# Causal attention with eight sequences on one core: one PSUM bank moved from projections to query scores

**Profiler page.** The page is one execution under the profiler, slowest core; times in us unless marked ns, Lnnn a source line. Parts: engine busy times, 40 slices in busy tenths (PEclk is TensorE's granted clock), DMA queues, the critical chain, the costliest instruction groups (busy, mean ns, idle before and its releaser), DMA issues. The chain is left out here.

```text
span 2334.5 us, 41875 instructions
## 1 busy us (share of the span) xinstructions
PE 2143.8 (92%) x13788; PEld 1749.8 (75%) x13789; DVE 1132.4 (49%) x3298; ACT 974.9 (42%) x1907; POOL 661.7 (28%) x889
## 2 busy tenths in 40 slices
PE   7997888779999889999999699889999999999998
PEld 5664455458999656666666477789899999999997
DVE  4543777755433477777765255254222222222245
ACT  2221555333444345555555223311455555555310
POOL 1111777752601234444422122127000000000063
PEclk9997999879999979999998799799999999999999
DMA  9940000123222332222221100155111111111043
GB/s 312 386 154 1 1 1 32 44 75 114 71 68 87 88 92 92 92 92 92 92 75 38 57 4 4 53 198 174 37 32 36 34 34 36 31 36 31 28 116 100
DMA packets 153119, 183.46 MB, mean 79 GB/s; under 512 B 27602, under 2 KB 121362, under 8 KB 152850
## 3 DMA queue, kind: packets, MB, share of 16 engines
q1 hardware_dynamic: 137730, 145.34, 19.3%
q0 software_dynamic: 12288, 33.57, 4.7%
q10 hardware_dynamic: 2960, 2.75, 0.5%
HBM read 73.34 MB, written 74.19 MB: 63 GB/s over the span
## 5 line engine op out<-in xcount | busy, mean ns | idle before, releaser
L2549 DVE CUSTOM_DVE_ANT_0 a_s_ps<-a_s_ps,a_causal 128x512 f32<-128x512 f32 (+3 forms) x512 | 241.7, 511 | 119.3 <-PE a_s_ps L2339 117.6
L2472 ACT ACTIVATE a_prob<-a_st_ps 128x512 f32<-128x512 f32 (+1 forms) x384 | 197.1, 526 | 201.1 <-PE a_st_ps L2355 195.5
L1995 PE MATMUL e_up_ps<-e_xT,e_ring 128*128 128x128 f32 x2272 | 276.7, 275 | 0.0
L1995 PEld LDWEIGHTS e_up_ps<-e_xT,e_ring 128*128 128x128 f32 x2272 | 270.6, 192 | 3.7
L1947 POOL DMA_INDIRECT e_wgu<-slots_y,slot x64 | 61.0, 952 | 620.7 <-DMA slots_y<-e_y 576.4
L2030 ACT ACTIVATE e_hT<-e_up_ps 128x512 f32<-128x512 f32 x103 | 61.5, 597 | 370.6 <-PE e_y_ps L2005 363.1
L2025 ACT ACTIVATE e_ring<-e_wgu 128x512 f32 (+2 forms) x355 | 180.9, 531 | 77.5 <-PE e_up_ps L1995 75.8
L2005 PE MATMUL e_y_ps<-e_wd,e_hT 128*128 x852 | 195.7, 379 | 0.0
L2355 PE MATMUL a_st_ps<-rf_qs,a_ks 128*128 128x512 f32 (+3 forms) x512 | 178.8, 392 | 5.3 <-DMA rf_qs<-a_m_lo 3.7
L2263 POOL TENSOR_SCALAR_AFFINE_SELECT a_prob<-a_prob 128x256 f32<-128x256 f32 x256 | 98.3, 409 | 286.4 <-ACT a_prob L2472 286.2
L2057 DVE COPY e_xT<-e_xt_ps 128x256 f32<-128x256 f32 x103 | 43.7, 425 | 279.6 <-PE e_xt_ps L1963 279.2
(11 more groups left out here) (453 smaller groups left out, 4039.4 us busy)
## 6 DMA issues: line engine op xcount, KB each, us to landing
slots_x<-zero_row SPq DMA_DIRECT2D x4, 8448.0 KB, 50.0
e_xin<-slots_x SPq DMA_DIRECT2D x142, 128.0 KB, 2.0
rf_qs<-late_w SPq DMA_DIRECT2D x128, 128.0 KB, 2.4
a_ks<-late_w SPq DMA_DIRECT2D x120, 128.0 KB, 2.3
slots_x<-e_y SPq DMA_DIRECT2D x71, 128.0 KB, 1.7
slots_y<-e_y SPq DMA_DIRECT2D x71, 128.0 KB, 1.7
e_wgu<-in_L_ffn_wg SPq DMA_DIRECT2D x8, 688.0 KB, 9.7
e_wgu<-in_L_ffn_wu SPq DMA_DIRECT2D x8, 688.0 KB, 10.9
```

The lines of the kernel that those rows point to most:

```text
L1995: last = pe.matmul(up_ps[:, j, bank, (first + n) * P:(first + n + 1) * P], weights, xT[:, j, k * P:(k + 1) * P], start=k == 0, stop=k == K ...
L2472: act.activation(prob[:, n % 2, u // 3, (u % 3) * BANK:(u % 3) * BANK + cols], st_ps[:, u % 2, 0:cols], ACT.Exp).then_inc(exp_done, 1)
L2549: last = dve.tensor_tensor_reduce(s_ps[:, u % 2, off:off + cols], s_ps[:, u % 2, off:off + cols], causal[:, S - cols:], 1.0, -3.0e38, ALU. ...
```

**Starting point.**

| what | value |
|---|---|
| time, median of 3 | 2336.68 us (2332.88 to 2337.11) |
| profiled execution, its own time | 2336.21 us |
| its span | 2334.5 us |
| mean granted TensorE clock | 0.954 of full speed |
| L2339, first scores by query to last, the stretch that the change acts in | 816.5 to 1270.3 us |
| TensorE busy, whole span (PE) | 92% |
| VectorE busy, whole span (DVE) | 49% |
| ScalarE busy, whole span (ACT) | 42% |
| ScalarE exponential of a unit (L2472), x384 | 526 ns mean |
| VectorE maxima pieces (L2549), x512 | 511 ns mean |

**Task.**

```python
def _L1_attn_ref(x, W_kqv, b_kqv, W_proj, b_proj, slopes):
    kqv = x @ W_kqv + b_kqv
    k, q, v = jnp.split(kqv, 3, axis=-1)      # each (b, s, 16 heads, 16)
    attn = jnp.einsum('bqhd,bkhd->bhqk', q, k) * (1.0 / jnp.sqrt(jnp.float32(D)))
    rel = (j - i).astype(jnp.float32)
    bias = slopes[:, None, None] * jnp.tril(rel)
    bias = jnp.where(j > i, NEG_INF, bias)
    attn = jax.nn.softmax(attn + bias[None], axis=-1)
    y = jnp.einsum('bhqk,bkhd->bqhd', attn, v).reshape(b, s, e)
    return y @ W_proj + b_proj

    x = x + _L1_attn_ref(_layernorm(x, axis=-1), L1_attn_W_kqv, ...)
```

**Patch.** s_ps gets three banks and work one. A unit of scores by query then waits for the maxima of three units before, where it was two. Turning rows, keeping columns, turning heads and keeping heads are each cut in two halves of one bank, in slots of their own; several of the projections move to other slots. For the first sequence queries, keys and values are projected into idle score banks, and at the end the last sequence's heads and outputs too. On the queue of SyncE the transfers that spread groups 0 and 1 of the next sequence are issued behind the maxima of the third group (group 2) of this one.

```diff
+    FREED_AT = {1: (0, 1), 2: (2,)}
...
-    VALUES_AT, KEEP_VALUES_AT = {0: 0, 1: 1, 2: 2, 4: 3}, {6: 0, 7: 1}
-    ROWS_AT, TURN_ROWS_AT, KEEP_ROWS_AT = {1: 0, 3: 1, 4: 2, 5: 3}, 9, 9
-    QK_AT, HIGH_QK_AT, LOW_QK_AT = {11: 0, 13: 1, 34: 2, 37: 3}, {12: 0, 14: 1, 35: 2, 38: 3}, {13: 0, 15: 1, 36: 2, 39: 3}
-    TURN_HEADS_AT, KEEP_HEADS_AT, PROJECT_AT, ADD_AT = 20, 20, {22: 0, 24: 1, 26: 2, 29: 3}, {26: 0, 31: 1}
+    VALUES_AT, KEEP_VALUES_AT = {2: 0, 4: 1, 7: 2, 8: 3}, {6: 0, 9: 1}
+    ROWS_AT, TURN_ROWS_AT, KEEP_ROWS_AT = {1: 0, 3: 1, 4: 2, 5: 3}, {10: 0, 12: 1}, {10: 0, 12: 1}
+    QK_AT, HIGH_QK_AT, LOW_QK_AT = {14: 0, 17: 1, 34: 2, 37: 3}, {14: 0, 17: 1, 34: 2, 37: 3}, {15: 0, 18: 1, 35: 2, 38: 3}
+    TURN_HEADS_AT, KEEP_HEADS_AT, PROJECT_AT, ADD_AT = {20: 0, 22: 1}, {20: 0, 22: 1}, {24: 0, 25: 1, 28: 2, 29: 3}, {26: 0, 30: 1}
...
-        work = ps("work", [P, 2, BANK])
-        s_ps, st_ps = ps("s_ps", [P, 2, BANK]), ps("st_ps", [P, 2, BANK])
+        work = ps("work", [P, BANK])
+        s_ps, st_ps = ps("s_ps", [P, 3, BANK]), ps("st_ps", [P, 2, BANK])
+        qk_bank = lambda b, i: (work[:, :], s_ps[:, 2, :], work[:, :], st_ps[:, 0, :])[i] if b == 0 else work[:, :]
+        v_bank = lambda b, i: s_ps[:, i, :] if b == 0 else work[:, :]
+        heads_bank = lambda b, k: s_ps[:, k, :] if b == B - 1 else work[:, :]
+        out_bank = lambda b, i: (s_ps[:, 2, :], work[:, :])[i] if b == B - 1 else work[:, :]
...
-                    if b + 1 < B and gr < G - 1:
-                        spread_group(b + 1, gr)
+                    if b + 1 < B and gr in FREED_AT:
+                        for early in FREED_AT[gr]:
+                            spread_group(b + 1, early)
...
             def project_v(b, t):
-                if t % 2 == 0:
-                    pe.wait_ge(qk_lo, (4 * b + 3 if b else 1) + t // 2)
+                if b and t == 0:
+                    pe.wait_ge(qk_lo, 4 * b + 4)
+                elif b and t == 2:
+                    pe.wait_ge(v_kept, 2 * b + 1)
...
+            def turn_rows(b, k):
+                if k == 0:
+                    pe.wait_ge(v_kept, 2 * b)
+                    pe.wait_ge(norm.rows_done, b * TB + TB)
+                else:
+                    pe.wait_ge(norm.columns_done, 1 + KT * (b - 1) + k)
+                for t in range(TB):
+                    last = pe.transpose(work[:, t * P:(t + 1) * P], norm.rows[0][:, t, k * P:(k + 1) * P], g.ident[:, :])
+                last.then_inc(norm.turned, 1)
...
             def score_by_query(s):
+                if s < 2:
+                    pe.wait_ge(v_kept, s + 1)
...
-                after(pe, max_done, s - 1)
+                after(pe, max_done, s - 2)
...
+            def keep_columns(b, k):
+                act.wait_ge(norm.turned, 1 + KT * (b - 1) + k + 1)
+                act.wait_ge(v_done, 2 * b)
+                act.activation(norm.xnT[:, k, :], work[:, :], ACT.Copy).then_inc(norm.columns_done, 1)
+
+            def keep_heads(b, k):
+                act.wait_ge(heads_turned, KT * b + k + 1)
+                after(act, w_done, 2 * b)
+                act.activation(oT[:, k, :], heads_bank(b, k), ACT.Copy).then_inc(heads_kept, 1)
```

More of the change, by code:

```diff
@@ L2176, in l1_attention @@
         norm = front.norm
-        norm.psum, norm.rows = work, [front.pieces(1, TB, D)]
+        norm.rows = [front.pieces(1, TB, D)]
         w_v, w_qk, bias, w_out, b_out, qs = front.w_v, front.w_qk, front.bias, front.w_out, front.b_out, front.qs
@@ L2308, in project_qk @@
                 if i == 0:
[L2309 to L2315, removed]
+                    pe.wait_ge(norm.columns_done, 1 + KT * b)
+                if b == 0 and i == 2:
+                    pe.wait_ge(qk_lo, 1)
+                elif b >= 2 and i == 2:
+                    pe.wait_ge(x_done, 2 * b)
+                elif b and i:
+                    pe.wait_ge(qk_lo, 4 * b + i)
                 for k in range(KT):
-                    last = pe.matmul(work[:, i % 2, :], w_qk[:, k, i % 2, i // 2], norm.xnT[:, k, :], start=k == 0, stop=k == KT - 1)
+                    last = pe.matmul(qk_bank(b, i), w_qk[:, k, i % 2, i // 2], norm.xnT[:, k, :], start=k == 0, stop=k == KT - 1)
                 last.then_inc(qk_done, 1)
             def project_v(b, t):
-                if t % 2 == 0:
-                    pe.wait_ge(qk_lo, (4 * b + 3 if b else 1) + t // 2)
+                if b and t == 0:
+                    pe.wait_ge(qk_lo, 4 * b + 4)
+                elif b and t == 2:
+                    pe.wait_ge(v_kept, 2 * b + 1)
                 for k in range(KT):
-                    last = pe.matmul(work[:, t // 2, (t % 2) * D:(t % 2 + 1) * D], norm.xnT[:, k, t * P:(t + 1) * P],
+                    last = pe.matmul(v_bank(b, t // 2)[:, (t % 2) * D:(t % 2 + 1) * D], norm.xnT[:, k, t * P:(t + 1) * P],
                                      w_v[:, k, :], start=k == 0, stop=k == KT - 1)
@@ L2336, in score_by_query @@
                 head = gr * GH + u // 3
-                after(pe, max_done, s - 1)
+                after(pe, max_done, s - 2)
                 for t, off in Q_UNITS[u % 3]:
-                    last = pe.matmul(s_ps[:, u % 2, off:off + (t + 1) * P], qs[0:ROW_M, head, t * P:(t + 1) * P],
+                    last = pe.matmul(s_ps[:, u % 3, off:off + (t + 1) * P], qs[0:ROW_M, head, t * P:(t + 1) * P],
                                      ks[0:ROW_M, head, 0:(t + 1) * P], start=True, stop=True)
@@ L2349, in score_by_key @@
                 n, u = s // UNITS, s % UNITS
+                if s == 0:
+                    pe.wait_ge(qk_lo, 4)
                 if u == 0:
@@ L2379, in turn_outputs, with turn_heads @@
                 last.then_inc(o_turned, 1)
-            def turn_heads(b):
-                pe.wait_ge(o_normed, G * (b + 1))
-                if b + 2 < B:
+            def turn_heads(b, k):
+                if k == 0:
+                    pe.wait_ge(o_normed, G * (b + 1))
+                if b == B - 1:
+                    pe.wait_ge(max_done, SLOTS)
+                elif k:
+                    pe.wait_ge(heads_kept, KT * b + k)
+                elif b + 2 < B:
                     pe.wait_ge(qk_lo, 4 * (b + 2) + 2)
@@ L2386, in turn_heads @@
                     pe.wait_ge(v_kept, 2 * B)
-                for k in range(KT):
-                    for t in range(TB):
-                        last = pe.transpose(work[:, k, t * P:(t + 1) * P], o[:, t, k * P:(k + 1) * P], g.ident[:, :])
+                for t in range(TB):
+                    last = pe.transpose(heads_bank(b, k)[:, t * P:(t + 1) * P], o[:, t, k * P:(k + 1) * P], g.ident[:, :])
                 last.then_inc(heads_turned, 1)
@@ L2393, in project_out @@
                 if t == 0:
-                    pe.wait_ge(heads_kept, b + 1)
+                    pe.wait_ge(heads_kept, KT * b + KT)
+                elif t == 2 and b < B - 1:
+                    pe.wait_ge(x_done, 2 + 2 * b + 1)
                 for k in range(KT):
-                    last = pe.matmul(work[:, t // 2, (t % 2) * D:(t % 2 + 1) * D], oT[:, k, t * P:(t + 1) * P], w_out[:, k, :],
+                    last = pe.matmul(out_bank(b, t // 2)[:, (t % 2) * D:(t % 2 + 1) * D], oT[:, k, t * P:(t + 1) * P], w_out[:, k, :],
                                      start=k == 0, stop=k == KT - 1)
@@ L2428, in _ @@
                 if b + 1 < B:
-                    if at == TURN_ROWS_AT:
-                        norm.tensor(b + 1, free=[(v_kept, 2 * b + 2)])
+                    if at in TURN_ROWS_AT:
+                        turn_rows(b + 1, TURN_ROWS_AT[at])
                     if at in QK_AT:
@@ L2433, in _ @@
                 if b:
-                    if at == TURN_HEADS_AT:
-                        turn_heads(b - 1)
+                    if at in TURN_HEADS_AT:
+                        turn_heads(b - 1, TURN_HEADS_AT[at])
                     if at in PROJECT_AT:
@@ L2444, in _ @@
             pe.wait_ge(x_done, 2 * B)
-            turn_heads(B - 1)
+            for k in range(KT):
+                turn_heads(B - 1, k)
             for t in range(TB):
@@ L2458, in high_qk @@
                     act.wait_ge(spread[1], SPREAD * (b + 1))
-                act.activation(hi[:, i % 2, :], work[:, i % 2, :], ACT.Identity, bias=bias[:, i % 2, i // 2:i // 2 + 1]).then_inc(qk_hi, 1)
+                act.activation(hi[:, i % 2, :], qk_bank(b, i), ACT.Identity, bias=bias[:, i % 2, i // 2:i // 2 + 1]).then_inc(qk_hi, 1)
             def high_maxima(n):
@@ L2481, in keep_values, with rows_of @@
                 after(act, o_done, G * b)
-                act.activation(v[:, 2 * i:2 * i + 2, :, 0:HD], work[:, i, :].rearrange("p (t h d) -> p t h d", t=2, h=HEADS),
+                act.activation(v[:, 2 * i:2 * i + 2, :, 0:HD], v_bank(b, i).rearrange("p (t h d) -> p t h d", t=2, h=HEADS),
                                ACT.Copy).then_inc(v_kept, 1)
-            def keep_heads(b):
-                act.wait_ge(heads_turned, b + 1)
```

(29 more changed lines are left out.)

**Effect.** About level: a run takes 0.42% more time than it did.

The changed kernel takes 2346.37 us (median of 10 runs, 2342.25 to 2350.74) against 2337.03 us before (10 runs, 2332.26 to 2341.69): a ratio of 1.0042, 95% interval 1.0029 to 1.0054. It is slower by some 10 us, where 18 us faster was forecast. The traces overstate this: the profiled execution after took 2350.85 us at a mean granted clock of 0.949, the longest time and the lowest clock of its twelve executions (the others had 0.950 to 0.957), so the two traces lie 14.6 us apart (spans of 2349.1 and 2334.5 us) where the medians lie 9.3 us apart.

What follows compares the result with a forecast made beforehand. The prediction took TensorE to set the time (55.64 of 60 us busy), so only its idle time could be won. Savings of 27 us less 9 us added gave 18 us net: 2318 us, range 2303 to 2333.

Steps and rivals of the forecast that it cites:

- The third unit: Scores by query: the third bank lets VectorE fall one unit further behind, saving 14 of 16.1 us of waits for maxima.
- 8 for halves: Columns and heads kept in halves, a slot or more between copy and use: about 8 us of waits go.
- 2 for the queue: Transfers to the next sequence: later spreading leaves the queue free for the maxima, saving 2 of 3.7 us.
- 3 for the start: Kernel start: last two projections of queries and keys no longer stand 7.3 us behind the values' copy; 3 us saved.
- 9 for the copies of the values: One projection bank: TensorE meets ScalarE's copy of the values twice in each of 7 sequences, 0.6 to 0.7 us each.
- the way to the other side: Single-bank handovers stall TensorE and VectorE's lag delays low parts: 32 us against 27, 2342 us; slower by over 0.2%: 0.08.

**Why the prediction was wrong.**

The forecast was 2318 us, 27 us saved and 9 us added. Measured were 2346.37 us, some 10 us more than before. The third unit was counted at 14 us and brought 10. All the rest was counted as a net saving of 4 us (8 for halves, 2 for the queue, 3 for the start, less 9 for the copies of the values) and cost 19 us: this is where the sum failed.

**Main cause: one bank for all projections and turned rows costs more than the third score bank brings.** With the change but scores held to two units, so that the lag of three units was gone and all the rest was left, the kernel took 2357.53 us, 0.84% (19 us) above the kernel before. The third unit brings back 0.42% and leaves the measured 1.0042. When the second half of the values got a bank of its own instead, 2357.53 fell to 2343.68 us: 14 of the 19 us hang on TensorE's stalls for ScalarE's two copies of the values a sequence.

This is such a stall in the changed kernel (start us, us, engine, line; in brackets idle time and releaser):

```profile
1074.52 0.38 ACT L2501 ACTIVATE a_prob<-a_st_ps 128x256 f32<-128x256 f32 x1 [0.83 <-PE a_st_ps L2377]
...
1074.80 0.59 ACT L2517 ACTIVATE late_w<-x_rows,a_offset,a_rstd 128x256 f32<-128x256 f32 x1
...
1075.02 0.28 PE L2366 MATMUL a_m_ps<-ident,a_most 128*16 128x128 f32 x1
1075.29 0.59 ACT L2501 ACTIVATE a_prob<-a_st_ps 128x512 f32<-128x512 f32 x1
1075.77 0.60 ACT L2511 ACTIVATE a_v<-a_work 128x512 f32<-128x512 f32 x1
...
1076.42 1.13 PE L2332 MATMUL a_work<-rf_w_v,late_w 128*128 128x256 f32 x4 [1.12 <-ACT a_v L2511]
...
1077.82 0.60 ACT L2501 ACTIVATE a_prob<-a_st_ps 128x512 f32<-128x512 f32 x1 [1.46 <-PE a_st_ps L2377]
```

TensorE's last work ends at 1075.30 us. ScalarE works without a stop from 1074.52: an exponential, a normalised row of the next sequence (L2517), the next exponential, and only then the copy of the values, which ends at 1076.37. TensorE may refill the bank at 1076.42. ScalarE then runs dry for 1.46 us in its turn: the two engines alternate. By the rule of the Trainium skill (PSUM — Partial Sum Buffer, section "PSUM bank collisions raise a hardware error") TensorE may not write a bank while another engine reads it, and the kernel must keep them apart with semaphores. The trace agrees, in so far as the matmul starts 0.05 us after the copy's end.

**Point by point:**

- *Most of the waits for maxima go, 14 us.* Right in kind: the 16.1 us that the forecast read (830 to 1300 us) became 4.7, over the whole stretch 21.2 us became 7.0. As time the third unit was worth 10 us.
- *Columns and heads kept in halves save 8 us.* Wrong. The old waits of 9.6 us for whole copies went, but turned rows, columns and heads still wait 5.6 us (3.3, 1.5 and 0.8) and 8.2 us of waits for VectorE's low parts (4.2 and 4.0) came, which the sum held at nothing. The prediction named them only as the way to the other side: stalls at several uses of the bank, 4.5 us in each of 7 sequences, and low parts delayed by VectorE's longer lag. All waits on the bank came to 27.1 us, 3.9 us in each of 7. Of the lag there is little: with scores held to two units the low parts were waited for 5.8 us instead of 8.2. A bank is free when its last reader is done, here the low part that follows the high part one slot later.
- *TensorE meets ScalarE's copies of the values at 0.6 to 0.7 us twice a sequence, 9 us.* Right in kind, too small: TensorE stood 1.1 and 0.9 us, 13.3 us in all, and 14 us as time. The sum set a copy behind one exponential; in the trace above a normalised row of 0.59 us stands ahead of both, so that the exponential starts only when TensorE's other work is over. Ahead of the second copy it is the high part of the maxima, 0.25 us. A slot later for the values and for what follows them took 12 us off (2334.62 us).
- *The later spreading leaves the queue free for the maxima, 2 us.* Wrong sign. The waits for placed maxima rose from 3.7 to 9.9 us over the whole stretch. It was not the moved groups 0 and 1 that mattered (back in their old place, with all else changed, the kernel took 2401.64 us, ratio 1.0240), but the spread of group 2, which was left where it was. The queue of SyncE in the changed kernel, with the maxima's low part:

```profile
996.71 0.57 SPq L2215 DMA_DIRECT2D rf_qs<-late_w  x1
...
1001.23 0.27 DVE L2597 SCALAR_TENSOR_TENSOR a_m_lo<-a_m_ps,a_m_hi 16x128 fp32r<-16x128 f32 x1
...
1002.97 0.59 SPq L2231 DMA_DIRECT2D rf_qs<-a_m_hi  x1
1003.60 0.59 SPq L2231 DMA_DIRECT2D rf_qs<-a_m_lo  x1
...
1005.48 0.79 PE L2377 MATMUL a_st_ps<-rf_qs,a_ks 128*128 128x512 f32 x1 [2.02 <-DMA rf_qs<-a_m_lo]
```

  Eight issues take 6.3 us (996.71 to 1002.97), and only behind them the next sequence's first maxima go out, ready since 1001.50: they stand 1.5 us. From the start of the spread to TensorE it is 8.8 us here and was 8.4 us before (996.36 to 1004.75), with a wait of 0.6 us then. The chain is hardly longer than it was; TensorE, freed of waits for maxima, comes to it sooner: with scores held to two units it waited 3.0 us there instead of 8.8. With the spread behind the maxima the changed kernel took 2335.26 us, 0.48% less. The Trainium skill (DMA: Bandwidth & Descriptors, section "Anatomy of one DMA — SWDGE (gpsimd) path", where it is said of DMA engines in general) says that "any semaphore wait happens on the issuing sequencer before dispatch"; the queue rows agree: its first transfer goes out at 996.71 us, 0.03 us after the end of VectorE's low part that the spread waits for (996.68), and the queue issued nothing from 989.57 us until then.
- *At the start the last two projections no longer stand behind the copy of the values, 3 us.* 2.1 us up to the first scores (19.4 us after the first projection instead of 21.6; before them TensorE now waits 6.9 us for the slope rows), and nothing further on: from the first projection to the second copy of values of the next sequence it is 106.6 us where it was 105.7.
- *The clock.* The sum left it out. In the profiled executions three of six sequences after the change had a mean granted clock of 0.95 to 0.97 and took 60.6 to 63.0 us instead of some 59.1; before, one of the six did (0.97). That is one execution each: over the whole kernel the mean granted clock was 0.949 to 0.957 in twelve executions after the change and 0.948 to 0.959 in 25 of the kernel before, so a loss of clock by the change is not shown.

**What the sum comes to.** With both costs lowered, the slot later and the spread behind the maxima, the changed kernel took 2326.37 us, ratio 0.9937, 15 us below the kernel before. That this is near the forecast's 18 us is not shown to be the forecast's mechanism: in its trace six sequences take 346.11 us against 344.44 before, so the waits saved and the waits added about cancel there, and what was gained lies outside them, where no run divides it.

**What stays open.** How much of the 11 us of the spread's new place is TensorE's wait, and how much the clock that it kept. In the profiled executions idle time is 4.0 us of 10.3 and busy time at a lower clock 6.3, and ten executions with the spread behind the maxima had a mean granted clock of 0.953 to 0.962, where the changed kernel's twelve had 0.949 to 0.957. But with scores held to two units, where no wait for placed maxima was over 0.7 us, a sequence still had a mean clock of 0.95 and took 63.15 us, so the clock is not tied to that wait alone. No run tried the spread behind the maxima, or the new slots, in the kernel before, so how much of those 11 us the old kernel was losing too is not known.

**What to carry to other kernels.**

A bank taken from one use to buffer another must be priced by all the handovers that the first use then serialises: for each, from the producer's last write through the last reader (and what stands ahead of that reader in its engine's order) to the next write, less the work that the producer really has in between. When a wait is removed from the bounding engine, list what it will reach sooner, above all small urgent transfers that stand behind large early ones in an in-order queue. Slots and transfer order belong together: move the slots that make a transfer ready and the order of the queue has to move too, or a small urgent transfer stands behind large ones that came ready just before it.

**What the runs showed of the hardware.**

The granted clock fell to half after a short stop of TensorE in a stretch in which it was otherwise busy most of the time. Windows of 2 us of the changed kernel around the wait of 2.02 us, the columns being (us, length, then busy us of PE, PEld, DVE, ACT, POOL, then PEclk, DMA share, GB/s):

```profile
1002.00:1004.00 2.00, 1.00 (x6) 0.69 (x6) 1.70 (x9) 1.28 (x3) 1.29 (x5) 1.00 0.64 201
1004.00:1006.00 2.00, 0.52 (x1) 0.50 (x2) 0.37 (x2) 0.00 (x0) 0.55 (x2) 0.67 0.28 87
1006.00:1008.00 2.00, 2.00 (x8) 1.83 (x7) 1.12 (x6) 1.32 (x3) 0.00 (x0) 0.50 0.54 175
...
1010.00:1012.00 2.00, 2.00 (x10) 0.36 (x7) 0.76 (x2) 0.00 (x0) 0.77 (x2) 0.62 0.28 94
1012.00:1014.00 2.00, 2.00 (x18) 1.58 (x20) 1.04 (x5) 1.52 (x3) 0.00 (x0) 1.00 0.00 0
```

TensorE was busy 1.5 of 4 us, and the clock then stood at 0.50 (1.2 of 2.4 GHz) although it worked without a pause; four 128x256 matmuls of the values took 1.91 us there and 1.03 us at full clock. The sequence came out 4.0 us longer than one at full clock (63.03 against 59.05 us): 2.8 us more busy time (55.65 against 52.83) and 1.2 us more idle time. The other two falls in these six sequences came right after waits of 1.12 us for placed maxima (at 1126.65 and 1246.81 us); after waits of 1.12 us for a copy of the values (1076.42, 1137.32 us) and of 1.10 us for placed maxima (1187.53 us) the clock stayed at 1.00. The length of one stop alone does not decide it.
